# GpSimd scales x to the normalised tile in the first stage; two halves of Q are computed one tile earlier

**Profiler page.** One profiled execution on the slowest core, in us unless ns is written; L12 is line 12 of the kernel. 1 busy time (PEld: TensorE's weight loads), 2 busy tenths in 40 slices (PEclk: granted clock), 3 DMA queues, 4 the chain that ended last, 5 costly groups with the idle time before them and its releaser, 6 DMA issues.

```text
span 1914.1 us, 29225 instructions; the slowest of 8 cores (1908.9 to 1914.1 us)
## 1 busy us (share of the span) xinstructions
PE 1812.6 (95%) x10709; PEld 956.1 (50%) x10896; DVE 871.5 (46%) x1737; ACT 741.3 (39%) x1004; POOL 52.0 (3%) x102
## 2 busy tenths in 40 slices
PE   2799899999999999999989999999999999999999
PEld 2566555555555555555544444444444444444444
DVE  4554277777777777777774312221222122122210
ACT  4666387777777777777774000000000000000000
POOL 0000000000000000000000000000000000000000
PEclk9889999999999999999999999999999999999999
DMA  9857321221221222122125854564465456545620
GB/s 246 238 190 189 66 36 33 45 39 30 45 45 23 45 45 34 34 45 44 25 45 95 176 106 105 127 134 97 108 134 122 101 115 135 113 101 124 134 66 22
DMA packets 30522, 174.94 MB, mean 91 GB/s; under 512 B 3504, under 2 KB 7600, under 8 KB 15792
## 3 DMA queue, kind: packets, MB, share of 16 engines
q0 software_dynamic: 14112, 102.80, 31.1%
q1 hardware_dynamic: 16272, 70.26, 10.5%
HBM read 259.06 MB, written 16.78 MB: 144 GB/s over the span
## 4 chain that ended last, share of the span: by engine, by line
PE 89%; issue 4%; ACT 2%; DVE 2%; DMA 2%; DVEq 0%; ACTq 0%; SPq 0%
PE psE L709 23%; PE psE L675 23%; PE psQ L557 19%; PE psV L670 6%; PE psT L652 6%; PE psS L638 5%; PE psKV L596 3%; DMA xblk<-x 2%; PE psV L557 2%; PE psT L573 2%; ACT xn_tm L484 1%; DVE qat L385 1%; DVE sb L402 1%; ACT pt L533 1%; ACT pb L522 0%
## 5 line engine op out<-in xcount | busy, mean ns | idle before, releaser
L675 PE MATMUL psE<-xnt,wit 128*128 128x512 bf16 x2005 | 447.3, 379 | 3.2 <-DVE wit L428 1.0
L557 PE MATMUL psQ<-xnt,wqs 128*128 128x512 bf16 x1794 | 431.0, 379 | 18.2 <-DVE qat L385 12.8
L709 PE MATMUL psE<-qat,wot 128*128 128x512 bf16 x2007 | 444.6, 379 | 2.2
L533 ACT COPY pt<-psT 128x1024 bf16<-128x1024 bf16 (+5 forms) x384 | 292.5, 796 | 142.0 <-PE psT L652 142.0
L522 ACT ACTIVATE pb<-sb,mx 128x2048 bf16<-128x2048 f32 (+7 forms) x256 | 322.1, 1258 | 49.3 <-DVE mx L402 47.9
L709 PEld LDWEIGHTS psE<-qat,wot 128*128 128x128 bf16 x2048 | 200.5, 98 | 241.5
L402 DVE CUSTOM_DVE_ANT_0 sb<-psS,rel_s 128x1024 f32<-128x1024 f32 (+3 forms) x256 | 261.4, 1021 | 130.1 <-PE psS L638 112.3
L675 PEld LDWEIGHTS psE<-xnt,wit 128*128 128x128 bf16 x2048 | 199.8, 98 | 240.0 <-issue 1.8
L455 DVE SCALAR_TENSOR_TENSOR wit<-wit,sct 128x4096 bf16<-128x4096 bf16 x31 | 137.2, 4425 | 318.8 <-DMA wit<-wqi 318.8
L557 PEld LDWEIGHTS psQ<-xnt,wqs 128*128 128x128 bf16 x1888 | 173.8, 98 | 180.8 <-issue 15.4
L464 DVE TENSOR_TENSOR xo<-psE,xo 128x512 f32<-128x512 f32 x64 | 41.2, 686 | 375.4 <-PE psE L675 375.4
(11 more groups left out here) (44 smaller groups left out, 604.1 us busy)
## 6 DMA issues: line engine op xcount, KB each, us to landing
xblk<-x SPq DMA_DIRECT2D x16, 2048.0 KB, 11.9
wqs<-wq POOLq DMA_DIRECT2D x32, 1024.0 KB, 8.5
wit<-wqi POOLq DMA_DIRECT2D x32, 1024.0 KB, 11.0
wot<-wo POOLq DMA_DIRECT2D x32, 1024.0 KB, 17.5
xo<-xT SPq DMA_DIRECT2D x32, 512.0 KB, 17.3
out<-xo SPq DMA_DIRECT2D x32, 512.0 KB, 13.4
wkvb<-wkv POOLq DMA_DIRECT2D x1, 2048.0 KB, 25.4
sct<-scales SPq DMA_DIRECT2D x32, 64.0 KB, 16.2
```

Of the source, the lines that this page charges most:

```text
L533: e.copy(bass.AP(pt, c0, [[18 * 512, 128], [512, b - a], [1, 128]]), psT[:, i % 2 * 1024:i % 2 * 1024 + (b - a) * 128].rearrange("p (i c) ...
L557: ins = e.matmul(q_bank(i)[:], wqs[:, w0:w0 + 128], xnt[:, dt * 1024 + qc * 512:dt * 1024 + (qc + 1) * 512], start=(dt == 0), stop=(dt == 31))
L675: return e.matmul(e_bank(ob, half), wit[ob % 3][:, dt * 128:(dt + 1) * 128], xnt[:, dt * 1024 + half * 512:dt * 1024 + (half + 1) * 512], ...
L709: ins = e.matmul(e_bank(ob, half), wot[ob % 4][:, h * 128:(h + 1) * 128], qat[:, h * 1024 + half * 512:h * 1024 + (half + 1) * 512], start ...
```

**Old kernel.**

- median of 3 runs: 1915.44 us (lowest 1915.32)
- profiled execution, its time: 1915.61 us
- its span on the slowest core (core 6): 1914.1 us
- TensorE busy: 1812.6 us (95%)
- VectorE, ScalarE, GpSimd busy: 871.5, 741.3, 52.0 us
- 1 to 60 us: TensorE busy, granted clock, DMA share: 19.93 us, 0.97, 0.98
- 60 to 110 us: 41.72 us, 0.83, 0.68
- 110 to 220 us: 102.14 us, 0.94, 0.60
- TensorE idle until ScalarE's `xn_tm` (8 times): 52.4 us

**Task.**

```python
xn = (x - mean) / sqrt(var + 1e-5)               # x: 4 x 2048 x 4096
q  = (xn @ Wq) -> 32 heads of 128                # Wq 4096 x 4096
k, v = split(xn @ Wkv)                           # one head of k and v for all heads
probs = softmax(causal(q @ k.T / sqrt(128) + slope[h] * (pos_k - pos_q)))
attn  = (probs @ v) @ Wo                         # Wo 4096 x 4096
ffn   = xn @ ((w_q - 128) * scales).T            # int weights, a scale per block of 32
return x + attn + ffn
```

**Change tried.**

`normed(t)` moves from ScalarE's program to GpSimd's, as a multiply and add by the same two numbers of a row. GpSimd's loads of Wq are issued between these tiles: heads 0 and 1 after tile 2 (before: once the third block of x had landed), head h from 2 on after the tile that follows the last half of head h - 2. On ScalarE the square root of the next tile stands before the third eviction of a tile, where it stood before the fourth. Half 0 of head 1 moves from tile 6 to tile 5, half 0 of head 4 from tile 15 to tile 14.

```diff
-Q_FILL = {4: [(0, 0)], 6: [(1, 0)], 8: [(0, 1)], 9: [(1, 1)], 10: [(2, 0)], 11: [(2, 1)],
-          12: [(3, 0)], 13: [(3, 1)], 15: [(4, 0)], 16: [(4, 1)]}
+Q_FILL = {4: [(0, 0)], 5: [(1, 0)], 8: [(0, 1)], 9: [(1, 1)], 10: [(2, 0)], 11: [(2, 1)],
+          12: [(3, 0)], 13: [(3, 1)], 14: [(4, 0)], 16: [(4, 1)]}
...
+def q_tile(h):
+
+    return max(t for t in Q_FILL for f, _ in Q_FILL[t] if f == h)
...
         def gpsimd_program(e):
             e.dma_start(out=ident[:], in_=ident_d).then_inc(ident_ld, 16)
-            e.wait_ge(ld[0], 16)
-            e.dma_start(out=wkvb[:], in_=wkv_d).then_inc(wkv_ld, 16)
-            e.wait_ge(ld[2], 16)
-            for h in range(NH):
+            def wq_load(h):
                 if h >= 2:
                     e.wait_ge(q_ok, q_done(h - 2))
                 e.dma_start(out=wqs[:, (h % 2) * D:(h % 2 + 1) * D], in_=wq_d[h]).then_inc(wq_ld[h % 2], 16)
+
+            def normed(t):
+                s, b2 = 2 - t % 3, t % 2
+                e.wait_ge(ln_ok, t + 1)
+                if t >= 2:
+                    e.wait_ge(tr_ok, 4 * (t - 1))
+                e.tensor_scalar(xn_tm[:, b2 * D:(b2 + 1) * D], xblk[:, s * D:(s + 1) * D],
+                                lnmv[:, b2 * 4 + 2:b2 * 4 + 3], lnmv[:, b2 * 4 + 3:b2 * 4 + 4], ALU.mult, ALU.add
+                                ).then_inc(xn_ok, 1)
+
+            e.wait_ge(ld[0], 16)
+            e.dma_start(out=wkvb[:], in_=wkv_d).then_inc(wkv_ld, 16)
+            for t in range(NT):
+                normed(t)
+                if t == 2:
+                    wq_load(0)
+                    wq_load(1)
+                for h in range(2, NH1 + 2):
+                    if q_tile(h - 2) + 1 == t:
+                        wq_load(h)
+            for h in range(2, NH):
+                if h >= NH1 + 2 or q_tile(h - 2) + 1 >= NT:
+                    wq_load(h)
...
         def scalar_program(e):
...
-            def normed(t):
-                s, b2 = 2 - t % 3, t % 2
-                e.wait_ge(ln_ok, t + 1)
-                if t >= 2:
-                    e.wait_ge(tr_ok, 4 * (t - 1))
-                e.activation(xn_tm[:, b2 * D:(b2 + 1) * D], xblk[:, s * D:(s + 1) * D], AF.Identity,
-                             bias=lnmv[:, b2 * 4 + 3:b2 * 4 + 4], scale=lnmv[:, b2 * 4 + 2:b2 * 4 + 3]
-                             ).then_inc(xn_ok, 1)
...
             std(0)
-            normed(0)
             for t in range(NT + 1):
                 if t < NT:
...
-                        if gr == 3 and t + 1 < NT:
+                        if gr == 2 and t + 1 < NT:
                             std(t + 1)
...
-                    if t + 1 < NT:
-                        normed(t + 1)
```

**Forecast.** TensorE was taken to bound the first stage once loads caught up, waiting for the normalised tile. Early tiles -3.4, tiles 6 and 7 -2.5, the hole behind tile 14 -6.4: together -12.3 us, forecast 1903 us, range 1892 to 1924.

**After the run.** New time over old: 0.9928, so faster.

The kernel takes 1901.82 us (median of 6 runs, lowest 1900.36) against 1915.32 us before in the same comparison: 13.5 us less, ratio 0.9928 with a 95% interval of 0.9912 to 0.9944. The profiled execution took 1900.36 us (before 1915.61), its slowest core 1898.8 us (before 1914.1). The range of the kernel after is 1900.36 to 1902.12 us; that of the kernel before, over all comparisons, is 1914.09 to 1916.84 us.

A forecast was written before the change was run, and what follows sets the result against it.

The forecast's parts named there:

- The three terms of the sum: First stage: early tiles -3.4 us, tiles 6 and 7 -2.5 us, the hole behind tile 14 6.4 us; together -12.3 us.
- hole and slow restart: Behind each tile without a half of Q (5, 7, 14): TensorE waits 3.75 us, lower clock adds 2.6, about 6.4 us.
- P: GpSimd's time to scale one tile in the first stage, taken near 4.8 us from ScalarE's 3.80 and VectorE's 4.85.
- Up to tile 5: Early tiles: x for tile 5 lands at 71.02 whatever the order; its transposes start about 83.3 instead of 86.66, -3.4 us.
- Tiles 6 and 7: Now the two without Q: pitch 8.8 us instead of 9.25, and their two holes share one slow restart, -2.5 us.
- Attention and output shift with it: After the first stage: the attention and output stages are TensorE's and only shift, with no term of their own.
- The other side: First stage: slow GpSimd, above 8.6 us a tile even tiles with a half of Q pay; slower by over 2%: 0.08.
- The 30 us put on P = 10: First stage, scaling at 10 us: eight tiles with a half and five short pitches add about 30 us, 1933 us.

**Why the forecast was right.**

Forecast 1903 us, 1892 to 1924; measured 1901.8, with the kernel before at 1915.3. The main cause is what was named: ScalarE made the normalised tile only behind its last evictions of the tile before; on GpSimd the scaling starts behind the second eviction and runs beside TensorE's work. With the scaling on GpSimd and the halves of Q left at their old tiles, the kernel took 1901.99 us and the median core reached attention 12.9 us earlier. With the halves moved alone it took 1909.42 us and attention came 5.1 us earlier; with both it came 15.0 us earlier. They overlap, since both act on the hole (TensorE's idle time) before tile 15, and in the kernel's time the scaling alone already gives what both give.

That the number came so close is in part luck. The three terms of the sum were 3.4, 2.5 and 6.4 us, together 12.3; the median core gained 5.5, 4.3 and 5.2, together 15.0. The first two were too small and the last too large, and about 3 us of the first had a cause that the forecast had ruled out.

- *TensorE waits for the normalised tile, and a hole also costs clock; hole and slow restart cost 6.4 us.* Right in kind. On the slowest core, after the hole of 3.75 us before tile 15, the first 16 transposes took 1.86 us, against 1.06 without a hole. With the scaling moved and the halves left, the hole there was 2.05 or 2.06 us on every core; three cores passed it at full clock, and on five the clock fell, at a cost of 1.65 us. As a size 6.4 was too high: on the slowest core 5.2 us were gained from tile 14 to the first scores, and 0.9 of the rest went into a new wait for the eviction of K and V of tile 14, which no half of Q covers now.
- *P, GpSimd's time for the tile, near 4.8 us.* It was 3.75 us in all 16 cases (3.746 to 3.761), a little less than ScalarE's 3.80. The estimate from the neighbouring rows was 1 us too high, and that is why the first short pitch, from the start of a tile without a half of Q to the next, came out too long: forecast 8.8, measured 7.56 (tile 6 to 7). The Trainium skill, GPSIMD Engine Reference, section "Performance versus the Vector engine", gives 1.03 cycles an element for a body of up to two operations; at the 1.2 GHz of that page 4096 elements would be an estimated 3.5 us, 6% under the 3.75 of the trace. The same section also gives about 1.8 cycles as the best case of a tight loop, which would be an estimated 6.1 us; the trace does not bear that out for this operation.
- *Up to tile 5: -3.4 us, x landing at 71.02 us whatever the order.* The step that failed, in its reason. The order matters: x for tile 5 landed at 64.8 us. With the loads of heads 0 and 1 of Wq put back to their old place tile 5 started 2.9 us later and the kernel took 1905.6 us. Nor does tile 5 hang on its own block of x: its transposes follow tile 4's half of Q without a wait, 15.0 us behind tile 4, in both kernels. What counts is tile 4, which started at 67.36 us instead of 71.57 on the slowest cores, and at 70.19 with the loads put back: 1.4 us by the scaling, 2.8 by the loads. The gain up to tile 5 was 5.5 us on the median core, 4.3 between the two slowest cores.
- *Tiles 6 and 7: -2.5 us.* By the forecast's own terms, two pitches shorter by 0.45 us and one slow restart of 2.6 less, it would be 3.5. Measured 4.3 on the median core, 5.6 between the slowest ones. The first hole shrank to 2.05 us; four cores, the slowest among them, passed it at full clock. On the other four the clock fell, and it cost nothing, since tile 8 was not ready earlier. The second pitch stayed at 9.24 us, for another reason than the forecast gave: VectorE, in program order, starts the statistics of tile 8 only after the eviction of K and V of tile 5. With those statistics earlier the pitch fell to 7.5 to 7.9 us.
- *Attention and output shift with it.* Right: 1683.5 us before and 1683.4 us after from the first scores to the end, on the slowest cores.
- *The other side: a slow GpSimd, where from P = 8.6 us on even a tile with a half pays.* It did not come. With the scaling done twice, 7.5 us, those tiles kept their pitch of 12.24 us and the kernel took 1917.2 us; the threshold was not reached, so the growth beyond it stays untested. The 30 us put on P = 10 were low by the forecast's own terms: eight tiles longer by 1.4 us and five by 5.2 make 37.

One part of the diff went in without a price: the square root stands one eviction earlier. The forecast used it, since it let the scaling start behind the second eviction, but did not say that this hangs on the root's place. Put back alone, it costs 3.0 us (1904.8 us), a fifth of the gain.

**What to carry to other kernels.**

An operation on an in-order engine is priced by what stands before it in that engine's program, not by its own length: 3.8 us on ScalarE and 3.75 us on GpSimd did the same work, but the second could start one or two evictions earlier. When a hole is closed on one engine, look at which engine's program order ends the next one (here the square root, then the statistics behind an eviction), and what load will be needed sooner: with the statistics of tile 8 earlier, the 2 us gained were waited away at a weight load on five cores of eight. In a stage that begins bound by loads (DMA share 0.98 up to 60 us), put off those not needed yet; two weight loads issued 10 us later brought x for tile 4 forward by 2.8 us or more.

**What the runs showed of the hardware.**

GpSimd's multiply and add with two numbers of a row, 128x4096 f32 to bf16, takes 3.75 us, as long as ScalarE's (3.80), and did not slow VectorE's statistics, part of which run at the same time (in the kernel after, GpSimd from 63.35 to 67.10 us, statistics from 64.82 to 69.67): they took 678 ns each without it, 678 ns with one such pass a tile and 677 ns with two, at most 695 ns in all three kernels. The Trainium skill, GPSIMD Engine Reference, section "Specifications", names contention with VectorE for its instructions in a two-port mode or with two SBUF inputs. These statistics have one SBUF input, and the trace agrees that they are not slowed; what happens to the other kinds no run here was made to show.

The same place in the program does not cost the same on every core. In the kernel after, tile 8 starts 9.24 us behind tile 7 on all eight cores, but the next pitch, 12.24 us at full clock, was 12.24 on two cores, 13.50 on two, 13.90 on two and 15.07 on two. Core 2 (12.24) and core 3 (15.07), transposes of tiles 7 and 8 and of tile 8:

```profile
96.88 1.31 PE L586 MATMUL psT<-ident_s,xn_tm 128*128 128x128 bf16 x16 [2.06 <-POOL xn_tm L325]
106.12 1.05 PE L586 MATMUL psT<-ident_s,xn_tm 128*128 128x128 bf16 x16 [2.09 <-POOL xn_tm L325]
```

```profile
109.68 1.87 PE L586 MATMUL psT<-ident_s,xn_tm 128*128 128x128 bf16 x16 [3.74 <-POOL xn_tm L325]
```

Granted clock (the third number from the end) behind the start of tile 8, core 2 and core 3:

```profile
106.00:111.00 5.00, 4.88 (x61) 4.61 (x62) 4.22 (x10) 2.59 (x4) 0.00 (x0) 1.00 0.84 288
```

```profile
112.00:115.00 3.00, 3.00 (x20) 2.39 (x19) 0.65 (x4) 1.08 (x3) 1.43 (x1) 0.50 0.84 339
```

Core 3 had waited 3.74 us for tile 8 and ran at 0.50, 1.2 GHz; core 2 ran at 1.00, 2.4 GHz. Core 2's wait was only 2.09 us because its clock had fallen one tile earlier: the granted clock was 0.51 from 98 to 101 us, so tile 7 took 1.65 us longer and ate that much of the wait. A low clock there was free, since tile 8 was not ready. The four cores that waited 3.74 us for tile 8 all lost 1.3 to 2.8 us behind it; of the four that waited 2.1 us, two lost nothing and two 1.65 us. So the first stage ends up to 6.5 us apart on the cores of one run (208.91 to 215.45 us), and the slowest core is the one that counts.
